# A DLRM tower on eight cores: GpSimd's per-item weighing moved between the gathers, and TensorE's first output half moved earlier

**Profile.** The page is one execution under the profiler, slowest core; times in us unless marked ns, Lnnn a source line. Parts: engine busy times, 40 slices in busy tenths (PEclk is TensorE's granted clock), DMA queues, the critical chain, the costliest instruction groups (busy, mean ns, idle before and its releaser), DMA issues.

```text
span 142.4 us, 3017 instructions; the slowest of 8 cores (139.3 to 142.4 us)
## 1 busy us (share of the span) xinstructions
PE 94.8 (67%) x1218; PEld 77.4 (54%) x1218; DVE 69.3 (49%) x143; ACT 53.6 (38%) x133; POOL 94.7 (67%) x90
## 2 busy tenths in 40 slices
PE   0052382595755998399940000599999998999994
PEld 0042171583622993496740000348669887999992
DVE  1689806705879339524510000669889076061250
ACT  3014545133264168150862000047677174312222
POOL 0688777878888888888797879985786908200200
PEclk9999999999985579758996555559999999999999
DMA  4899229310501010111010101000000000000000
GB/s 108 187 306 297 47 33 313 95 28 19 165 14 30 14 28 9 28 23 26 11 32 16 21 18 18 0 0 5 0 5 0 5 5 0 7 7 0 0 0 0
DMA packets 4420, 6.83 MB, mean 48 GB/s; under 512 B 1267, under 2 KB 2294, under 8 KB 4406
## 3 DMA queue, kind: packets, MB, share of 16 engines
q1 hardware_dynamic: 2054, 4.50, 10.7%
q0 software_dynamic: 1664, 1.71, 6.2%
q10 hardware_dynamic: 688, 0.44, 1.0%
HBM read 6.64 MB, written 0.00 MB: 47 GB/s over the span
## 4 chain that ended last, share of the span: by engine, by line
POOL 50%; PE 30%; issue 12%; DVE 3%; DMA 2%; ACT 1%; POOLq 0%
POOL emb L302 38%; POOL wl_c L294 9%; PE z_ps L367 5%; PE form_ps L399 4%; PE top_ps L399 4%; PE gram_ps L378 2%; PE top_ps L419 2%; PE moved_ps L389 2%; DMA ids_sb<-in_ids 2%; PE z_ps L419 2%; PE u_ps L354 2%; POOL items L264 2%; POOL z_n L258 2%; PE u_ps L399 1%; PE end_ps L399 1%
## 5 line engine op out<-in xcount | busy, mean ns | idle before, releaser
L302 POOL DMA_INDIRECT emb<-in_table,idx x52 | 54.4, 1046 | 18.2 <-issue 14.5
L367 PE MATMUL z_ps<-u_sb,ws_z 128*128 128x512 f32 x32 | 18.9, 719 | 2.4 <-ACT u_sb L565 2.4
L817 DVE TENSOR_TENSOR z_n<-z_ps,z_rs 128x512 f32<-128x512 f32 x16 | 11.1, 691 | 19.1 <-POOL items L264 18.6
L378 PE MATMUL gram_ps<-items 128*32 128x32 f32 x512 | 7.1, 204 | 17.8 <-POOL items L264 17.5
L258 POOL TENSOR_TENSOR z_n<-z_n,late_sb 128x512 f32<-128x512 f32 x11 | 12.5, 1136 | 8.3 <-DVE z_n L817 8.3
L378 PEld LDWEIGHTS gram_ps<-items 128*32 128x32 f32 x512 | 6.1, 115 | 18.7 <-POOL items L264 17.9
L334 PE MATMUL form_ps<-front_sb,emb 128*128 128x128 f32 x26 | 6.4, 378 | 13.1 <-DMA emb<-in_table,idx 13.1
L334 PEld LDWEIGHTS form_ps<-front_sb,emb 128*128 128x128 f32 x26 | 4.2, 191 | 19.5 <-DMA emb<-in_table,idx 13.8
L354 PE MATMUL u_ps<-wsi_w,emb_s 128*128 128x192 f32 (+4 forms) x64 | 13.8, 374 | 0.4 <-DVE emb_s L800 0.4
L807 DVE TENSOR_REDUCE z_sum<-z_sq 128x16 f32<-128x512 f32 x16 | 10.5, 678 | 6.6 <-ACT z_sq L572 6.5
L264 POOL TENSOR_TENSOR items<-z_n,late_sb 128x512 f32<-128x512 f32 x11 | 13.0, 1179 | 0.9
(11 more groups left out here) (113 smaller groups left out, 165.0 us busy)
## 6 DMA issues: line engine op xcount, KB each, us to landing
wl<-in_wl_pairs SPq DMA_DIRECT2D x4, 512.0 KB, 11.6
w<-in_w_top SPq DMA_DIRECT2D x1, 1280.0 KB
emb<-in_table,idx POOLq DMA_INDIRECT x52, 2.5
w<-in_w_top SPq DMA_DIRECT2D x1, 512.0 KB
front_sb<-in_front SPq DMA_DIRECT2D x1, 503.0 KB, 6.4
dense<-in_dense_t ACTq DMA_DIRECT2D x1, 256.0 KB
wd<-in_wd_t ACTq DMA_DIRECT2D x1, 128.0 KB
ids_sb<-in_ids SPq DMA_DIRECT2D x1, 52.0 KB, 2.9
```

The lines of the kernel that those rows point to most:

```text
L302: pool.indirect_dma_start(emb[:, t, j, h, :], None, table, bass.IndirectOffsetOnAxis(ap=idx[:, k:k + 1], axis=0)).then_inc(gathered[s], 16)
L367: pe.matmul(z, ws_z[:, h, :], u_sb[s % 2][h][:, :, :].rearrange("p b q -> p (b q)"), start=True, stop=True).then_inc(z_done, 1)
L378: last = pe.matmul(gram_ps[PR * q:PR * (q + 1), s % 2, g, :], items[:, c, 1:PR + 1], items[:, c, 0:PR], start=True, stop=True)
L817: dve.tensor_tensor(z_n[h][:, :, :], z_ps[h][:, :, :], z_rs[h][:, :].unsqueeze(2).to_broadcast([P, QB, PR]), ALU.mult).then_inc(z_read, 1)
```

**Old kernel.**

| what | before |
|---|---|
| median of 3 executions | 144.0 us (143.46 to 144.65) |
| the profiled execution | 144.23 us |
| its span on the slowest core | 142.4 us |
| TensorE busy (matmul) | 94.8 us, 67% |
| VectorE busy | 69.3 us, 49% |
| ScalarE busy | 53.6 us, 38% |
| GpSimd busy | 94.7 us, 67% |
| granted TensorE clock, mean of the eight cores | 0.855 to 0.902 |

**Computes.**

```python
e = jnp.stack([tbl_f[ids[:, f]] for f in range(26)], axis=1)      # 26 gathers per batch row, 64 wide
x = layer_norm(dense_t @ Wd.T, gd, bd)
y = layer_norm(jnp.einsum('bnd,ed->bne', e, Ws), gs, bs)
y = jnp.einsum('bne,pn->bep', y, Wsi)
y = layer_norm(y, gsi, bsi)            # over the 32 interactions; gsi is the "weigh", bsi the "shift"
T = jnp.concatenate([x[:, None, :], swapaxes(y, 1, 2)], axis=1)   # 33 items of 128
Z = jnp.einsum('bnd,bmd->bnm', T, T)[:, TRIL_I, TRIL_J]           # 528 pair products
z = (layer_norm(Z @ Wl.T, gl, bl) * mask)                         # 512 wide, 384 in use
h = jnp.maximum(jnp.concatenate([z, r_dense_t], axis=1) @ W_top1 + b_top1, 0.0)
h = jnp.maximum(h @ W_top2 + b_top2, 0.0)
out = h @ W_top3
```

**Patch.** GpSimd centres four slices of `wl_c` instead of eight; ScalarE does the other four itself. GpSimd weighs and shifts half 1 of steps 1 to 4 between gathers: the weighing of a step is issued behind gather 35, 40, 44 and 48, the shift two gathers later. VectorE weighs and shifts half 0 of steps 1 to 7 and both halves of step 5 (there ahead of step 7's embedding work). TensorE transposes and applies the form of step 7 at the end of step 5's round instead of in its beginning; all of `over_pairs(0)` stands ahead of that, behind the pairs of step 4, and `hidden_1(0)` and `sum_squares(0)` go into the rounds of steps 6 and 7.

```diff
--- before.py
+++ after.py
@@ -32,7 +32,9 @@
 SPAN = (P - 1 + N - 1) // N + 1
 STEP_B = STREAMS * QB
 UNITS = TILES
-BY_POOL = {2: (0, 1), 3: (0, 1), 4: (0, 1), 5: (0, 1), 6: (0, 1), 7: (1,)}
+BY_POOL = {1: (1,), 2: (1,), 3: (1,), 4: (1,), 6: (1,), 7: (1,)}
+WEIGH_BEHIND = {35: 1, 40: 2, 44: 3, 48: 4}
+SHIFT_BEHIND = {37: 1, 42: 2, 46: 3, 50: 4}
 UB = B // UNITS
 
 
@@ -72,8 +74,6 @@
     WL_PARTS = 4
 
     CONST_BEFORE_U = {0: (0, 1), 1: (2, 3)}
-    BEFORE_U = {STEPS - 2: (0,)}
-    AFTER_M = {STEPS - 2: (1, 2, 3), STEPS - 1: (4, 5, 6, 7)}
     MOST = max(len(new_pairs(i)) for i in range(QUARTERS))
 
     with ExitStack() as ctx:
@@ -210,6 +210,7 @@
                                                          sem("sums_ready"))
         wd_ready, x_done, x_copied, x_summed, x_std, x_ready = (sem("wd_ready"), sem("x_done"), sem("x_copied"),
                                                                 sem("x_summed"), sem("x_std"), sem("x_ready"))
+        wl_ready_pool = sem("wl_ready_pool")
         wl_step, wl_ready, w1_ready = sem("wl_step"), sem("wl_ready"), sem("w1_ready")
         const_done, const_ready, dense_done, dense_ready = (sem("const_done"), sem("const_ready"), sem("dense_done"),
                                                             sem("dense_ready"))
@@ -285,13 +286,17 @@
 
         @block.gpsimd
         def _(pool):
-            def centre_wl(n):
+            def between(n):
 
                 late = n - (COLS - 4 * JJ)
-                if late >= 0 and late % 4 == 0 and late // 4 < JJ:
+                if late >= 0 and late % 4 == 0 and late // 4 < JJ // 2:
                     jj = late // 4
                     pool.wait_ge(wl_step, 2 * jj + 2)
-                    pool.tensor_scalar(wl_c[:, jj, :], wl[:, jj, :], wl_shift[:, jj:jj + 1], None, ALU.add).then_inc(wl_ready, 1)
+                    pool.tensor_scalar(wl_c[:, jj, :], wl[:, jj, :], wl_shift[:, jj:jj + 1], None, ALU.add).then_inc(wl_ready_pool, 1)
+                if n in WEIGH_BEHIND:
+                    weigh(pool, WEIGH_BEHIND[n], 1)
+                if n in SHIFT_BEHIND:
+                    shift(pool, SHIFT_BEHIND[n], 1)
 
             pool.wait_ge(idx_ready, 1)
             for s in range(STEPS):
@@ -301,7 +306,7 @@
                         k = (t * PAIRS + j) * STREAMS + h
                         pool.indirect_dma_start(emb[:, t, j, h, :], None, table,
                                                 bass.IndirectOffsetOnAxis(ap=idx[:, k:k + 1], axis=0)).then_inc(gathered[s], 16)
-                        centre_wl(k + 1)
+                        between(k + 1)
             def add_squares(v):
 
                 for c in range(1, ZC):
@@ -315,12 +320,12 @@
                                        pair_sq[:, c, :], ALU.add).then_inc(sq_added, 1)
 
 
-            for s in BY_POOL:
-                for h in BY_POOL[s]:
-                    weigh(pool, s, h)
-                    shift(pool, s, h)
-            for v in range(UNITS):
-                add_squares(v)
+            weigh(pool, STEPS - 2, 1)
+            shift(pool, STEPS - 2, 1)
+            add_squares(0)
+            weigh(pool, STEPS - 1, 1)
+            shift(pool, STEPS - 1, 1)
+            add_squares(1)
 
         @block.tensor
         def _(pe):
@@ -490,26 +495,20 @@
             for s in range(STEPS):
                 project(s, 0)
                 project(s, 1)
-                if s + 2 < STEPS:
+                if s + 3 < STEPS:
                     transpose(s + 2)
-                if s == STEPS - 2:
-                    pairs_ready(0)
-                    pe.wait_ge(wl_ready, JJ)
-                    pe.wait_ge(dense_ready, 2)
                 if s == 0:
                     pe.wait_ge(late_in, 16)
                     pe.wait_ge(w1_in, 16)
                 dense_hidden_const(CONST_BEFORE_U.get(s, ()))
-                over_pairs(0, BEFORE_U.get(s, ()))
                 if s + 1 < STEPS:
                     compress(s + 1)
-                if s + 2 < STEPS:
+                if s + 3 < STEPS:
                     apply_form(s + 2)
                 if s == 1:
                     dense_hidden(0)
                 if s == 2:
                     dense_hidden(1)
-                over_pairs(0, AFTER_M.get(s, ()))
                 if s >= 1:
                     if s == 1:
                         pe.wait_ge(x_ready, 3)
@@ -517,14 +516,24 @@
                         move(s - 2)
                     pair(s - 1, 0)
                     pair(s - 1, 1)
-            pe.wait_ge(w1_ready, ZC)
+                if s == STEPS - 3:
+                    pairs_ready(0)
+                    pe.wait_ge(wl_ready, JJ // 2)
+                    pe.wait_ge(wl_ready_pool, JJ // 2)
+                    pe.wait_ge(dense_ready, 2)
+                    over_pairs(0, range(2 * OC))
+                    transpose(STEPS - 1)
+                    apply_form(STEPS - 1)
+                if s == STEPS - 2:
+                    pe.wait_ge(w1_ready, ZC)
+                    hidden_1(0, range(2))
+                if s == STEPS - 1:
+                    hidden_1(0, range(2, H1C))
+                    sum_squares(0)
             move(STEPS - 2)
             pair(STEPS - 1, 0)
             pair(STEPS - 1, 1)
-            hidden_1(0, range(2))
             move(STEPS - 1)
-            hidden_1(0, range(2, H1C))
-            sum_squares(0)
             pairs_ready(1)
             over_pairs(1, range(2 * OC))
             hidden_1(1, range(1))
@@ -620,6 +629,9 @@
                 act.activation(wl_c[:, jj, :], wl[:, jj, :], ACT.Copy, accum_out=wl_mean[:, jj:jj + 1]).then_inc(wl_step, 1)
                 act.wait_ge(wl_step, 2 * jj + 1)
                 act.activation(wl_shift[:, jj:jj + 1], wl_mean[:, jj:jj + 1], ACT.Copy, scale=-1.0 / O).then_inc(wl_step, 1)
+                if jj >= JJ // 2:
+                    act.wait_ge(wl_step, 2 * jj + 2)
+                    act.activation(wl_c[:, jj, :], wl[:, jj, :], ACT.Identity, bias=wl_shift[:, jj:jj + 1]).then_inc(wl_ready, 1)
 
             def scale_w1(o):
 
@@ -671,13 +683,11 @@
                     std_emb(1)
                 square_z(s, 1)
                 std_z(s, 0)
-                if s + 2 < STEPS:
+                if s + 3 < STEPS:
                     copy_emb_t(s + 2)
                 std_z(s, 1)
                 if s >= 2:
                     copy_gram(s - 2)
-                if s == STEPS - 1:
-                    read_pairs(0, 0)
                 if s + 1 < STEPS:
                     copy_u(s + 1)
                 if s == 1:
@@ -692,10 +702,13 @@
                     scale_w1(2)
                 if s in (2, 3):
                     read_dense(s - 2)
+                if s == STEPS - 3:
+                    read_pairs(0, 0)
+                    read_pairs(0, 1)
+                    copy_emb_t(STEPS - 1)
                 if s + 2 < STEPS:
                     std_emb(s + 2)
             copy_gram(STEPS - 2)
-            read_pairs(0, 1)
             regroup(STEPS - 2)
             copy_gram(STEPS - 1)
             regroup(STEPS - 1)
@@ -867,6 +880,12 @@
                 scale_z(s, 0)
                 rstd_z(s, 1)
                 scale_z(s, 1)
+                if s == STEPS - 3:
+                    for h in own:
+                        weigh(dve, s, h)
+                    for h in own:
+                        shift(dve, s, h)
+                    own = []
                 if ahead:
                     times_emb(s + 2)
                 if 0 in own:
```

**Outcome.** The edit cost 2.0% of the run time.

The changed kernel took 150.46 us (median of 4, 146.27 to 154.68) against 143.8 us (143.46 to 144.65) before; the ratio is 1.020, with a 95% interval from 1.010 to 1.030. The ratio rests on the executions of 146.27 and 147.26 us; in the other two (153.66 and 154.68) core 3 ran longer still. The profiled execution took 147.26 us.

A forecast was written before the change was run, and what follows sets the result against it. GpSimd's serial queue was taken as the bound. Projection 7 some 6 us earlier plus 2 before over_pairs(1) gain 8 us, minus about 1.5 for half clock: span 136, plus 1.8, forecast 137.5 us, range 133.5 to 141.5.

The forecast's parts named there:

- What bounds the old kernel: GpSimd's serial queue: gathers run without pause to 86.6 us, only then is step 2 weighed; VectorE has stood 17.3 us.
- five steps are worked off behind the gathers: After GpSimd's gathers end at 86.6 us, five steps follow, and the projection of step 7 begins only at 112.75 us.
- The sum: Whole kernel: gain 8 us, minus about 1.5 for the half clock, span 136, time 1.8 above it.
- a stand of 5 us at step 6's transposition: TensorE waits once more, about 5 us, for step 6's gathers, which land near 80 us.
- 1.5 us more for the half clock: Loss of about 1.5 us from stretches at the half clock after TensorE's stand near 78 us.
- the 8 of the sum: Gain of 8 us: projection 7 some 6 us earlier, and 2 from the shorter distance to over_pairs(1).
- Where the gain comes from: Steps 2 to 4 leave the backlog, projection 7 some 6 us earlier; hidden_1(0) moved ahead gains 2.
- the backlog: Five steps worked off behind GpSimd's gathers; the change takes steps 2 to 4 out of it.
- one span for all cores: One span of 136 us was forecast for the kernel, with the time 1.8 us above the span.
- 1.8 us on its span: The kernel's time was taken to lie 1.8 us above the span of 136.
- The way to the other side: GpSimd's mid-queue waits for z delay gathers, over_pairs(0) at half clock takes 14 us: 145 us; slower by over 1%: 0.03.
- ScalarE's four extra centrings fall into slack: ScalarE's four added centrings, 0.6 us each, were to fall into slack.

**Why the prediction was wrong.**

The forecast was 137.5 us, 4.5% less than before, in a range of 133.5 to 141.5; measured were 150.46 us, 2.0% slower by the ratio (the medians lie 4.6% apart).

**The main cause.** On two cores of one die TensorE's results came up to 17 us late between 26 and 60 us, and the changed kernel has little slack left that makes this up. Such cores are called held here. Cores 1 and 3 so ended at 145.5 and 143.3 us, the other six at 133.8 to 137.1. The old kernel had such cores too: its core 7 was 21.8 us later than core 0 at step 3, 0.2 us at step 4, and ended at 141.3 us like the rest. There TensorE had nothing to do until GpSimd, its last gather issued near 82 to 86 us, weighed step 2; whatever came before about 87 us was free. The change filled this gap with steps 2 to 4, and the gap was the kernel's shelter. With 12 us of dummy work on ScalarE ahead of step 3's copy of u, six cores of the old kernel still ended at 137.8 to 141.5 us, core 0 at 141.3 (141.4 without). In the changed kernel the same work brought core 0 from 134.9 to 141.1 us, its step 3 being 5.7 us later; cores 4 and 6 rose by 2.9 and 2.5 us for 8.4 and 7.6 us at step 3.

**What bounds the old kernel: right, for an undisturbed core.** The prediction said that GpSimd's serial queue bounds it, and that five steps are worked off behind the gathers. With 12 us of dummy work on ScalarE ahead of step 0 the old kernel took 143.74 us, unchanged; with four of GpSimd's eight centrings given to ScalarE its last gather on core 0 started at 78.1 us instead of 84.8, and that core's span fell from 141.4 to 134.4 us.

**The sum: right on the core from which it was taken, and near on six of eight.** It had the last gather end at 89 to 90 us, a stand of 5 us at step 6's transposition, `over_pairs(0)` from 91.5 to 99, projection 7 near 107 and 1.5 us more for the half clock, `over_pairs(1)` 10.5 us behind it, and a span of 136. Core 6 has 90.0, 5.55 us, 92.2 to 99.6, 108.45, 10.5 us and 136.1; the six lie at 133.8 to 137.1. That the 1.5 us fit is luck in part: only 0.7 us came ahead of `over_pairs(0)`, where the clock was half; the rest came behind it at the full clock, where 8.85 us stood for the 8 of the sum.

**Where the gain comes from: not shown to be as the prediction tells it.** It laid 6 of the 8 us to steps 2 to 4 taken out of the backlog. Four centrings moved from GpSimd to ScalarE, and nothing else, brought cores 0 to 3 of the old kernel to 132.8 to 134.8 us, as early as the whole change does. The rest of the change without them left the undisturbed cores 2 and 3 at 140.1 and 137.7 us, against 140.9 and 139.6 in the old kernel. So no run shows that moving the weighings brought more than the 1 to 2 us of that last pair.

**The step that failed: one span for all cores.** The prediction took the slowest core of the old trace, core 6, for all of them, and laid 1.8 us on its span; for a core that is late at step 3 it had no term at all. On core 1 this term measures 11.7 us against the fastest core. The time is that of the slowest core, and whether a core was held could not be seen in spans that the slack had made equal. The waits of cores 5 and 7 in the old trace showed it: 12.68 us on ScalarE and 18.18 us on VectorE on core 7, 12.97 us on VectorE on core 5, all "remote".

**The way to the other side: only half seen.** It had the slower outcome come from GpSimd's waits for z between gathers, which hold up the gathers, and from `over_pairs(0)` at half clock, and gave it a chance of 0.03. The waits came, on the held cores: between its gathers GpSimd stood 14.4 us for z on core 1 against 1.0 on core 2, and its last gather started at 99.0 us against 87.6. What it waited for was z that TensorE had delivered late. `over_pairs(0)` ran 48 matmuls in 5.6 us on core 1, at the full clock.

**ScalarE's four extra centrings fall into slack: right for the undisturbed cores.** The long cores do not come from them: with all eight back on GpSimd the changed kernel took 151.51 us, and its core 7 again waited 12.74 us on ScalarE ahead of the first copy of u. Given to the old kernel alone they left its held die at 139.9 to 147.1 us; why that die was held longer there (to 80.5 us on core 5) is not shown.

**What stays open** is why TensorE is held. It is not the clock: in the profiled execution of the changed kernel core 1 had 0.883, core 4 0.888, and in another core 3 took 152.9 us at a granted clock of 0.978. It is no wait on data that the trace shows: in the old kernel with ScalarE's four centrings, 16 matmuls without such a wait took 14 us, the next 48 0.93 us. Code loading shows no sign either: on core 1 of the changed kernel the instruction queues moved nothing from 26 to 39 us, and their first packet came between 39 and 41 us; on core 2, not held, it came between 38 and 40. By the Trainium skill, "Runtime: NRT & Kernel Launch", section "Instruction fetch mechanics", the fetch of the next code block runs while the present one executes and is mostly hidden, and these rows show nothing against it.

What does go with the hold, in all eight profiles, is the number of DMA landing records: 276 to 679 on each core of the held die, fewest on its two odd cores, and 999 to 1,015 on each core of the other. In the changed kernel cores 0 to 3 have 582, 416, 628 and 433, and cores 4 to 7 have 1,003 to 1,010. The Trainium skill, "NOTIFIC — the notification-queue block", section "7.1 Overflow: three behaviours, one of which stalls the engine", says that the recording block's inner pipeline can hold back the engine rather than lose a record; whether that is at work was not tried, and no run here shows it. If it were, part of the 150.46 us would belong to the recording and not to the kernel.

How far GpSimd's waiting gathers, rather than TensorE's own order, carry the lateness on from step 3 can be estimated from core 1: TensorE stood 2.74 us for the gathers of step 6 and was 11.4 us behind core 2 when they came, so without GpSimd's waits it would still have been some 8.7 us behind.

**What to carry to other kernels.**

Where the metric is the slowest core, read the waits of every core, not the slowest core's alone: equal spans can hide cores that are 20 us late at a point where everyone waits anyway. Idle time that all engines share is also a buffer; before filling it, add up what the latest core already uses of it, and expect a gain only on the cores that use none. A dummy delay at the place in question, in both kernels, measures that buffer directly. And run each part of a change alone: here one small part, the four centrings, gave undisturbed cores as much as the whole.

**What the runs showed of the hardware that was not expected.**

- TensorE can stand idle up to 1.97 us between single matmuls with nothing to wait for that the profile shows: 16 matmuls in 14 us, then 48 in 0.93 us. GpSimd on a held core keeps pace: its 35th gather starts at 54.22 us there, and at 56.50 us on a core that is not held.
- This falls on one die at a time and most on its odd cores: cores 5 and 7 in the old kernel, 1 and 3 in the changed one, 5 and 7 again in the profiles of all six experiments. The first long wait of VectorE for TensorE's form was 18.18 us on core 7 of the old kernel and 18.34 us on core 1 of the changed one. The same die has 276 to 679 DMA landing records a core in its trace, the other 999 to 1,015.
- It ends or weakens by about 60 to 85 us; from step 4 on the old kernel's held cores keep pace with core 0 to 0.4 us a step.
- A longer stand was followed by the half clock. On cores 4 and 6 of the changed kernel TensorE stood 5.6 us, and then had a granted clock of 0.56 and 0.58 for 7 us, in which six matmuls of the form took 1.54 us; with a stand of 2.8 us at the same place the clock stayed at 1.00 and they took 0.86 us on core 4.
